# Graph layer and mixture-of-experts layer on one core: the prologue's order of work changed

**Profiler page.** How to read it: one execution, slowest core, us unless ns; L and a number is a source line. 1 busy time by engine, 2 the same in 40 slices (tenths; PEclk the granted TensorE clock), 3 DMA queues, 4 the chain that set the end, 5 groups by cost and what they waited for, 6 DMA issues and landing times.

```text
span 655.5 us, 10719 instructions
## 1 busy us (share of the span) xinstructions
PE 555.8 (85%) x3842; PEld 435.9 (67%) x3843; DVE 413.9 (63%) x805; ACT 316.7 (48%) x579; POOL 251.2 (38%) x219
## 2 busy tenths in 40 slices
PE   4776877799999999999999999925999999999900
PEld 2666767656756766766666665725989998889800
DVE  5866574687369777976986131589566664554541
ACT  2573766533252125124322300558776766777671
POOL 4450222203016005100700331025567877778763
PEclk9997899999899999999999999965999999999955
DMA  8160600020020310211122113779688989899995
GB/s 259 54 161 1 192 1 1 1 75 1 1 64 2 95 48 12 84 48 49 49 77 65 39 58 96 262 236 304 139 172 183 186 167 193 187 205 198 165 185 76
DMA packets 40302, 71.91 MB, mean 110 GB/s; under 512 B 10313, under 2 KB 14545, under 8 KB 39714
## 3 DMA queue, kind: packets, MB, share of 16 engines
q0 software_dynamic: 12704, 29.22, 22.6%
q1 hardware_dynamic: 26257, 37.34, 19.3%
q10 hardware_dynamic: 1288, 4.66, 2.4%
HBM read 46.07 MB, written 26.69 MB: 111 GB/s over the span
## 4 chain that ended last, share of the span: by engine, by line
PE 50%; DMA 13%; DVE 12%; POOL 10%; ACT 7%; issue 6%; SPq 1%; ACTq 0%; POOLq 0%; DVEq 0%
PE psum L1414 26%; PE psum L1398 9%; PE psum L1451 7%; POOL out_x L601 6%; DMA out_x<-y,target_i 6%; PE psum L1330 3%; POOL xg L594 3%; DVE hot_key L1047 2%; DMA slot_rows<-edge_pairs,start_i 2%; DVE hot_lo L1047 2%; DMA xg<-xt_d,token_i 2%; DMA b_now<-in_L_ffn_b 2%; DVE xT_rest L891 1%; DVE stat L861 1%; ACT y L823 1%
## 5 line engine op out<-in xcount | busy, mean ns | idle before, releaser
L663 ACT ACTIVATE counts<-psum 128x400 bf16<-128x400 f32 x125 | 62.6, 504 | 163.2 <-PE psum L1398 162.9
L1047 DVE TENSOR_TENSOR hot_key<-iota_key,key_w 128x1200 f16<-128x1200 f16 x125 | 105.7, 845 | 47.3 <-PE psum L1398 47.3
L1414 PE MATMUL psum<-counts,z_hi 125*128 125x500 bf16 x400 | 101.8, 375 | 1.6 <-ACT h L687 1.6
L601 POOL DMA_INDIRECT out_x<-y,target_i x54 | 88.5, 1639 | 36.3 <-SPq L480 15.0
L1414 PE MATMUL psum<-counts,z_lo 125*128 125x500 bf16 x400 | 101.5, 377 | 0.0
L1398 PE MATMUL psum<-hot_key,hot_lo 128*128 128x200 f16 x750 | 84.3, 250 | 15.6 <-DVE hot_lo L1047 14.9
L1398 PEld LDWEIGHTS psum<-hot_key,hot_lo 128*128 128x128 f16 x750 | 65.2, 98 | 39.0 <-issue 18.8
L566 POOL TENSOR_TENSOR h_lo<-h,h_hi 128x500 fp32r<-128x500 f32 x16 | 23.5, 1499 | 169.5 <-ACT h_hi L694 169.5
L1047 DVE TENSOR_TENSOR hot_lo<-iota_lo,lo_w 128x768 f16<-128x768 f16 x125 | 83.5, 668 | 0.0
L1414 PEld LDWEIGHTS psum<-counts,z_lo 125*128 125x128 f16 x400 | 39.3, 98 | 45.7 <-issue 1.1
L594 POOL DMA_INDIRECT xg<-xt_d,token_i x54 | 57.4, 1063 | 31.2 <-issue 15.5
(11 more groups left out here) (252 smaller groups left out, 1149.9 us busy)
## 6 DMA issues: line engine op xcount, KB each, us to landing
w_raw<-in_L_ffn_W SPq DMA_DIRECT2D x16, 512.0 KB, 6.8
b_now<-in_L_ffn_b SPq DMA_DIRECT2D x27, 256.0 KB, 4.9
x_res<-in_x SPq DMA_DIRECT2D x20, 224.0 KB
out_x<-x SPq DMA_DIRECT2D x20, 224.0 KB
xt_d<-xt SPq DMA_DIRECT2D x20, 224.0 KB
x_in<-in_x SPq DMA_DIRECT2D x2, 1120.0 KB
W_raw<-in_L_gnn_W ACTq DMA_DIRECT2D x2, 1024.0 KB, 5.4
out_x<-in_x SPq DMA_DIRECT2D x1, 1536.0 KB, 11.7
```

What stands on the lines that cost most here:

```text
L601: pool.indirect_dma_start(out=out[:, :], in_=y[:, k % YB, i], in_offset=None, out_offset=bass.IndirectOffsetOnAxis(ap=target_i[:, 2 * k + ...
L663: act.activation(counts[:, it % 2, :, place:place + W], psum[:, WIN + w % 2, 0:MW].rearrange("p (w h) -> p h w", w=W), ACT.Copy).then_inc( ...
L1047: ins = dve.tensor_tensor(hot[:, w % RING].rearrange("p s (n two) -> p s n two", two=2), iota[:].rearrange("p (o n two) -> p o n two", o=1 ...
L1414: ins = mm(psum[:, AGG + c, 0:GN], half[:, t, c * 128:(c + 1) * 128], counts[0:P, g % 2, t], start=(t == 0 and n == 0), stop=(t == T - 1 a ...
```

**Starting point.**

| what | value |
|---|---|
| time, median of 3 | 658.34 us (656.91 to 659.75) |
| profiled execution | 657.24 us, span 655.5 us |
| busy: PE, DVE, ACT, POOL | 555.8, 413.9, 316.7, 251.2 us |
| PE busy from 140 to 160 us | 20.00 of 20.00 us, granted clock 1.00 |
| PE busy from 200 to 400 us | 199.06 of 200.00 us, granted clock 1.00 |
| PE busy from 400 to 500 us | 78.69 of 100.00 us, granted clock 0.86 |

**Task.**

```python
agg = jax.ops.segment_sum(x[src], dst, num_segments=N_NODES)   # x here is _layernorm(x)
h = (1.0 + eps) * x + agg
h = jax.nn.relu(h @ W1 + b1)
out = h @ W2 + b2
...
x = x + _L0_gnn_ref(_layernorm(x, axis=-1), edge_index, ...)
x = x + _L0_ffn_ref(_layernorm(x, axis=-1)[None], ...)[0]
# _L0_ffn_ref: softmax gate over 8 experts, top 2, gelu(x @ W1[e] + b1[e]) @ W2[e] + b2[e], weighted and added
```

**Patch.** The normalised rows `xn` are written by ScalarE in the order in which they are read, and the transposes read every fourth column. On TensorE and VectorE, W1's absolute sums go ahead of the search for the largest destination; the gate's own weights come later. The two passes that find the high part of `src` become three passes of ScalarE. The first batches of statistics are of two tiles each. `ROWS_AT` and `FLAG_AT` are one tile later. After the flag, the one-hots of a tile are made ahead of the subtraction for the next. TensorE gets nine extra matmuls, into a bank that nothing reads, around the first transposes. The load of the last five tiles is issued by ScalarE's queue instead of SyncE's. Left out below: three constants of GpSimd for the new passes, `least16` put into other memory, and a semaphore merged into `tables`.

```diff
@@ -53,9 +53,9 @@
 HALF = T // 4
-BATCHES = ((0, 1), (1, 3), (3, 6), (6, 10), (10, 15), (15, 20))
+BATCHES = ((0, 2), (2, 4), (4, 6), (6, 10), (10, 15), (15, 20))
 ZF = 4
-ROWS_AT, FLAG_AT, ROWS_FIRST = 5, 7, 4
+ROWS_AT, FLAG_AT, ROWS_FIRST = 6, 8, 4
 GATE_UP = 11
...
@@ -412,8 +415,6 @@
 
-            sp.wait_ge(S["xn_ready"], 2 * HALF)
-            load_rows(sp, 5)
             sp.dma_start(b1_col[:], gb1.rearrange("(k p) -> p k", p=128), allow_slow_non_contiguous=True).then_inc(S["late_in"], 16)
...
@@ -636,8 +640,8 @@
                     act.wait_ge(S["xn_turned"], t - 2)
-                act.activation(xn[:, t % 3].rearrange("p (c q) -> p c q", c=KC), x_in[:, t % (2 * HALF)].rearrange("p (q c) -> p c q", c=KC),
-                               ACT.Identity, scale=rstd1[:, t:t + 1], bias=shift1[:, t:t + 1]).then_inc(S["xn_ready"], 1)
+                act.activation(xn[:, t % 3], x_in[:, t % (2 * HALF)], ACT.Identity, scale=rstd1[:, t:t + 1], bias=shift1[:, t:t + 1])\
+                   .then_inc(S["xn_ready"], 1)
 
...
@@ -708,23 +712,29 @@
 
+            act.wait_ge(S["src_in"], 32)
+            step(act.activation(pairs_sb[:, :, 1], src_i[:], ACT.Identity, scale=1.0 / T, bias=half_down[:]))
+            step(act.activation(pairs_sb[:, :, 1], pairs_sb[:, :, 1], ACT.Identity, bias=turn_up[:]))
+            act.activation(pairs_sb[:, :, 1], pairs_sb[:, :, 1], ACT.Identity, bias=turn_down[:]).then_inc(S["sources_ready"], 1)
+            roots(0)
             first_high(0)
-            roots(0)
             first_high(1)
...
             normal_columns(0)
-            roots(1)
             normal_rows(1)
...
                     normal_columns(t + 1)
-                for b in range(2, len(BATCHES)):
-                    if t == max(BATCHES[b][0] - 3, 1):
+                for b in range(1, len(BATCHES)):
+                    if t + 2 == BATCHES[b][0]:
                         roots(b)
...
                     normal_rows(t + 2)
+                if t + 2 == 2 * HALF:
+                    act.wait_ge(S["xn_ready"], 2 * HALF)
+                    load_rows(act, 5)
                 split_z(t)
...
@@ -830,26 +840,22 @@
             dve.wait_ge(S["wg_in"], 16)
-            step(dve.scalar_tensor_tensor(Wg_abs[:], Wg_sb[:], -1.0, Wg_sb[:], ALU.mult, ALU.max))
-            dve.tensor_scalar(Wg_abs[:], Wg_abs[:], LEAST, None, ALU.max).then_inc(S["wg_abs_ready"], 1)
-            dve.wait_ge(S["dst_in"], 32)
-            dst_v = dst_i[:].rearrange("p (c e) -> p c e", c=CPP)
-            step(dve.tensor_reduce(spans[:, 1], dst_v, AX.X, ALU.max))
-            dve.wait_ge(S["ident_ready"], 1)
-            dve.scalar_tensor_tensor(wide[:].rearrange("p (c q) -> p c q", c=CPP), spans[:, 1].rearrange("p (c o) -> p c o", o=1).broadcast_to([P, CPP, P]),
-                                     -float(MID), ident[0:P, 0:P].rearrange("p (o q) -> p o q", o=1).broadcast_to([P, CPP, P]), ALU.add, ALU.mult)\
-               .then_inc(S["spans_wide"], 1)
-
+            dve.scalar_tensor_tensor(Wg_abs[:], Wg_sb[:], -1.0, Wg_sb[:], ALU.mult, ALU.max).then_inc(S["wg_abs_ready"], 1)
             dve.wait_ge(S["w1_in"], 16)
...
                 dve.scalar_tensor_tensor(W1_abs[:, k], W1_raw[:, k], -1.0, W1_raw[:, k], ALU.mult, ALU.max).then_inc(S["w1_abs_ready"], 1)
-
-            def edge_sources():
-                dve.wait_ge(S["src_in"], 32)
-                step(dve.tensor_scalar(lo_part, src_i[:], 1.0 / T, 0.5 / T - 0.5, ALU.mult, ALU.add))
-                step(dve.tensor_scalar(lo_part, lo_part, ROUND, ROUND, ALU.add, ALU.subtract))
+            dst_v = dst_i[:].rearrange("p (c e) -> p c e", c=CPP)
+
+            def largest():
+                dve.wait_ge(S["dst_in"], 32)
+                step(dve.tensor_reduce(spans[:, 1], dst_v, AX.X, ALU.max))
+                dve.wait_ge(S["ident_ready"], 1)
+                dve.scalar_tensor_tensor(wide[:].rearrange("p (c q) -> p c q", c=CPP), spans[:, 1].rearrange("p (c o) -> p c o", o=1).broadcast_to([P, CPP, P]),
+                                         -float(MID), ident[0:P, 0:P].rearrange("p (o q) -> p o q", o=1).broadcast_to([P, CPP, P]), ALU.add, ALU.mult)\
+                   .then_inc(S["spans_wide"], 1)
 
             def edge_keys():
+                dve.wait_ge(S["sources_ready"], 1)
                 step(dve.scalar_tensor_tensor(edge_a[:].rearrange("p c e -> p (c e)"), lo_part, -float(T), src_i[:], ALU.mult, ALU.add))
...
@@ -896,7 +902,7 @@
             def centre_gate():
-                dve.wait_ge(S["wg_summed"], 1)
+                dve.wait_ge(S["wg_summed"], 2)
                 total = psum[:, WIN + 1, 0:NE].rearrange("p (o e) -> p o e", o=1).broadcast_to([128, KC, NE])
...
@@ -947,50 +953,51 @@
 
-            centre_gate()
-            find_chunk(0)
+            largest()
+            statistics(0)
             invert_scale()
             scale_weights(0)
-            statistics(0)
             scale_weights(1)
...
             scale_weights(3)
+            centre_gate()
             first_low(0)
             first_low(1)
-            find_chunk(1)
             low_columns(0)
+            edge_keys()
             statistics(1)
             scales(1)
-            edge_sources()
             low_columns(1)
-            edge_keys()
+            find_chunk(0)
+            find_chunk(1)
+            low_columns(2)
             statistics(2)
-            low_columns(2)
             scales(2)
+            low_columns(3)
             scale_back()
             find_starts()
-            low_columns(3)
             statistics(3)
+            low_columns(4)
             scales(3)
-            low_columns(4)
             compare_edges(0)
...
             compare_edges(1)
+            low_columns(6)
             smallest()
-            low_columns(6)
             close_rows()
+            low_columns(7)
             dve.wait_ge(S["flaws_done"], 1)
             dve.tensor_scalar(flag_i[:], psum[0:1, WIN, 510:511], 1.0, None, ALU.min).then_inc(S["range_ready"], 2)
-            dve.wait_ge(S["tables"], 2)
+            dve.wait_ge(S["tables"], 3)
             for k in range(SL):
...
                 if k == 1:
-                    low_columns(7)
+                    low_columns(8)
             dve.wait_ge(S["rows_used"], SL)
-            low_columns(8)
             statistics(4)
+            low_columns(9)
             scales(4)
...
@@ -1096,10 +1103,10 @@
             for t in range(FLAG_AT + 1, T):
+                for w in range(counted(t - 1), counted(t)):
+                    one_hots(w)
                 if t + 1 < T:
                     low_columns(t + 1)
-                for w in range(counted(t - 1), counted(t)):
-                    one_hots(w)
                 if t == 11:
...
@@ -1277,21 +1284,27 @@
             for k in range(KC):
-                mm(psum[:, WIN + 1, 0:NE], ones[:].broadcast_to([128, 128]), Wg_sb[:, k], start=(k == 0), stop=(k == KC - 1))
+                ins = mm(psum[:, WIN + 1, 0:NE], ones[:].broadcast_to([128, 128]), Wg_sb[:, k], start=(k == 0), stop=(k == KC - 1))
+            ins.then_inc(S["wg_summed"], 1)
+            mm(psum[:, WIN], part16[0:1].broadcast_to([1, 128]), least16[:], start=True, stop=False)
+            for n, k in enumerate((0, 2, 1, 3)):
+                pe.wait_ge(S["w1_abs_ready"] if k < 2 else S["w1_abs_too"], n // 2 + 1)
+                ins = mm(psum[:, WIN], part16[:].broadcast_to([128, 128]), W1_abs[:, k], start=False, stop=(n == KC - 1))
+            ins.then_inc(S["w1_summed"], 1)
             pe.wait_ge(S["wg_abs_ready"], 1)
+            mm(psum[:, WIN + 1, NE:2 * NE], part16[0:1].broadcast_to([1, 128]), least16[:, 0:NE], start=True, stop=False)
             for k in range(KC):
-                ins = mm(psum[:, WIN + 1, NE:2 * NE], ones[:].broadcast_to([128, 128]), Wg_abs[:, k], start=(k == 0), stop=(k == KC - 1))
+                ins = mm(psum[:, WIN + 1, NE:2 * NE], ones[:].broadcast_to([128, 128]), Wg_abs[:, k], start=False, stop=(k == KC - 1))
             ins.then_inc(S["wg_summed"], 1)
...
             ins.then_inc(S["spans_spread"], 1)
-            mm(psum[:, WIN], part16[0:1].broadcast_to([1, 128]), least16[:], start=True, stop=False)
-            for n, k in enumerate((0, 2, 1, 3)):
-                pe.wait_ge(S["w1_abs_ready"] if k < 2 else S["w1_abs_too"], n // 2 + 1)
-                ins = mm(psum[:, WIN], part16[:].broadcast_to([128, 128]), W1_abs[:, k], start=False, stop=(n == KC - 1))
-            ins.then_inc(S["w1_summed"], 1)
+
+            def stay_warm(n):
+                for k in range(n):
+                    mm(psum[:, SM + 1], part16[:].broadcast_to([128, 128]), W1_abs[:, k % KC], start=True, stop=True)
 
...
@@ -1305,7 +1318,7 @@
                 for c in range(KC):
-                    ins = pe.transpose(psum[:, SM + t % 2, c * P:(c + 1) * P], xn[:, t % 3, c * 128:(c + 1) * 128], ident[0:P, 0:P])
```

(19 more changed lines are left out.)

**Estimate beforehand.** TensorE, at 4.4 us a tile, was to bound the opened loop; gains of 12 + 4.5 + 4, minus 2 for the stride and 1 for the last statistics, made 17.5 us: 640 us, range 632 to 649.

**After the run.** Run time went down by 2.7%.

The changed kernel takes 639.89 us (median of 4; 639.78 to 641.05) against 658.24 us before, a ratio of 0.9732 with a 95% interval of 0.9705 to 0.976: 18.4 us less. The profiled execution took 639.89 us, with a span of 638.1 us.

The account below looks back on a forecast made before the run.

Parts of the forecast that it names:

- The open loop: Ten tiles between 70.75 and 128.98 us: one-hots ahead of VectorE's subtraction recover 12 of TensorE's 14 us idle time.
- ScalarE not the bound: Tile stretch: ScalarE's load is 3.96 us a tile, below TensorE's 4.4; its row falls from 1312 to 598 ns.
- The stride in the transposes: Transposes now reading every fourth column: at most 0.16 us more a tile, 2 us in all.
- One more tile in the wait for the edge rows: Ahead of the ten-tile stretch: one more tile fills TensorE's wait for the edge rows' gather, 4 to 5 us gained.
- a faster start with a shorter tail ahead of the sums: First tile's shorter products, partly lost in the edge-row wait, and the tail before the sums: about 4 us gained.
- The last statistics: Subtracted from the gain for the last statistics: 1 us.
- The feared loss of TensorE's clock later on: Work between 200 and 400 us, at granted clock 0.86, would take 32 us more, some 672 us; slower given 0.03.

**Why the prediction was right, and where its terms were not.**

The forecast was 640 us with a range of 632 to 649, and 639.89 us were measured. The main cause was named: with VectorE's subtraction for the next tile standing ahead of the one-hots, the turn of a tile, ScalarE's copy, the subtraction, the one-hots, the windows and the next tile's products followed one another in a ring of 5.79 us. One round of it in the kernel before, with VectorE's wait and the one-hots behind it:

```profile
77.43 0.59 PE L1308 MATMUL psum<-ident,xn 125*128 125x125 f32 x4
78.06 0.59 ACT L646 ACTIVATE xT_top<-psum 128x500 f16<-128x500 f32 x1 [0.81 <-PE psum L1308]
78.68 0.68 DVE L891 TENSOR_TENSOR xT_rest<-psum,xT_top 128x500 f16<-128x500 f32 x1 [2.79 <-ACT xT_top L646]
79.27 0.77 DVE L1047 TENSOR_TENSOR hot_key<-iota_key,key_w 128x1200 f16<-128x1200 f16 x1
...
81.82 0.68 PE L1398 MATMUL psum<-hot_key,hot_lo 128*128 128x200 f16 x6 [0.49 <-DVE hot_lo L1047]
82.33 1.05 PE L1330 MATMUL psum<-W_hi,xT_top 128*125 128x256 f16 x8
```

Changing that one order in the kernel before took it from 658.8 to 642.69 us, 16.1 us less; undoing it alone in the changed kernel gave 664.61 us, slower than before the change. So opening the ring is nearly the whole outcome. For the rest of the change there remain 0.9766 against 0.9732 of the time before, between this edit alone and the whole, with intervals that overlap. But the sum came out through terms that missed on both sides, so part of its closeness is luck.

- **The open loop, put at 12 us: too small.** The prediction took 12 of the 14 us in which TensorE stood idle, with 4.4 us a tile as the floor. With the order alone changed a tile takes 4.12 us, and ten tiles went from 58.46 to 42.18 us, 16.3 us less. TensorE's busy time in them fell from 44.41 to 41.52 us. So 13.4 us of the gain are idle time and 2.9 us are time that the trace had booked as busy. Of the 4.3 us of the miss, 1.4 are what the prediction held back, and 2.9 are the floor, which was read as TensorE's busy time divided by ten. That 4.4 contains the ends of runs of matmuls that stand before idle time: eight products are shown with 1.05 us, and the next eight start 0.89 us after them. When the idle time goes, those ends are covered by the next run, so the idle share understates what closing the gaps gives. VectorE's load was put too low as well, at 3.5 us a tile; in the open loop it was busy 4.1. In the kernel before, two runs of products of a tile and the windows' first run behind the gap:

```profile
77.86 1.05 PE L1330 MATMUL psum<-W_lo,xT_top 128*125 128x256 f16 x8
78.75 1.05 PE L1330 MATMUL psum<-W_hi,xT_rest 128*125 128x256 f16 x8
80.66 0.68 PE L1398 MATMUL psum<-hot_key,hot_lo 128*128 128x200 f16 x6 [0.86 <-DVE hot_lo L1047]
```

- **ScalarE not the bound: right.** The prediction had ScalarE's row fall by 0.7 us, to 598 ns, and TensorE, not ScalarE, as the largest load of the open loop. ScalarE fell from 1312 to 817 ns a row and not to the 598 ns of a dense read of PSUM, and it made no difference to the time: with the turned read put back into the changed kernel the time was 640.32 us.
- **The stride in the transposes, put at up to 2 us: too large.** Nine turns cost 5.8 us strided and 5.3 dense, 0.06 us a tile. The bound was taken from one turn of W2, 0.75 us in the chain; the others took 0.67.
- **One more tile in the wait for the edge rows (4 to 5 us) and a faster start with a shorter tail ahead of the sums (4 us): smaller, and then spent again.** The first tile's products got 0.9 us shorter (4.48 us instead of 5.34). But tile 1 (tiles count from 0) starts 1.9 us later than before (28.31 against 26.39 us), behind the later chunk search, and tile 5 still 0.8 us later (42.54 against 41.75). Only from tile 6 on, behind the wait for the edge rows, is the changed kernel ahead, by 2.7 us (49.77 against 52.43), and one more tile fits in ahead of TensorE's next wait. The tail from tile 19 to the sums got 0.2 us shorter. Against the kernel with the order alone changed, tile 10 starts 5.9 us earlier (69.39 against 75.31 us) and the sums at the same time (119.74 against 119.77). So the profiles show no net worth of these parts in the stage that they touch. By the medians it would be 2.8 us (642.69 and 639.89), by the ratios to the kernel before 2.2 us, with overlapping intervals.
- **The last statistics, put at 1 us: too small, and this is where the lead went.** The prediction had 1 us for five tiles' statistics. A third window and these statistics fall on tile 12, which takes 7.21 us; with three windows of 0.51 us and a tile's 3.15 us it would take 4.7. VectorE then waits 2.44 us for ScalarE's square root of the variances, which the change puts one tile later while VectorE asks for it at the same tile as before, and tile 13 takes 5.74 us instead of 4.17. These two tiles lose 4.1 us; in the kernel with the order alone changed tile 12 loses 1.0. That the later root makes the second of these losses is borne out by the kernel with the order changed and the flag later: there the root stayed at its old tile, VectorE has no such wait, and tile 13 takes 4.12 us, though tile 12 has three windows too. Two windows more are left at tile 10 (1.0 us), one more wait for ScalarE's copy of the counts costs 0.7, tile 10 itself 0.4 and the stride 0.5: 5.7 of the 5.9 us of the lead. In the kernel before, the ring's idle time hid all but 0.54 us of the same statistics (6.33 us for that tile instead of 5.79).

In the changed kernel this is VectorE's wait, with the one-hots that stand behind it:

```profile
87.74 0.19 DVE L876 RECIPROCAL rstd<-std 125x5 f32<-125x5 f32 x1 [2.44 <-ACT std L637]
...
88.05 0.78 DVE L1054 TENSOR_TENSOR hot_key<-iota_key,key_w 128x1200 f16<-128x1200 f16 x1
```

- **The feared loss of TensorE's clock later on did not come.** The prediction had a denser start costing up to 32 us of granted clock in the sums. From the sums' start to 384 us TensorE is busy 262.17 of 264.26 us at a granted clock of 0.99, before it was 261.64 of 264.22 us at 0.99.

What stays open is whether the other parts are worth anything, and which. The flag one tile earlier gave 642.4 us, the nine extra matmuls left out 642.7 us, and the later flag put on the kernel with the order alone 642.24 us, where ScalarE waited 6.93 us for the statistics of a square root that stands too early for it. Each of these medians lies 2.4 to 2.8 us above the whole change, the ratios to the kernel before 1.1 to 2.0 us, and each ratio has an interval that overlaps with that of the whole change. That the parts add up, or that they need one another, is not shown. The new order of W1 and the gate, ScalarE's passes over `src`, the first batches and the queue of the last load were not tried alone.

**What to carry to other kernels.**

Where every engine has idle time and the clock is full, follow one item round the engines: an engine's work that needs nothing of the ring but stands behind a member of it closes the ring, and moving it ahead of that member opens it. Here the move took 16 us off, and the engine's waits went with it. Take as the floor of a step the time between the starts of its matmuls in a stretch without gaps, not TensorE's busy time in a stretch with them. A lead won ahead of a full stage was lost here to the lumps of that stage: when the loop opens, VectorE goes from 3.5 to 4.1 us a tile, and statistics that used to hide no longer do.

**What the runs showed of the hardware.**

With the order alone changed, VectorE was busy 40.92 of 42.18 us in ten tiles, after 34.94 us for the same work before. Its instructions had got longer: the lesser one-hots, 128 rows of 768, took a mean of 776 ns instead of 550. The timeline of the changed kernel shows where: one of them, 0.55 us elsewhere, took 1.51 us while GpSimd subtracted two operands in SBUF:

```profile
71.25 1.67 POOL L557 TENSOR_TENSOR z_lo<-z,z_hi 125x512 f16<-125x512 f32 x1 [1.15 <-ACT z L660]
...
71.82 1.51 DVE L1054 TENSOR_TENSOR hot_lo<-iota_lo,lo_w 128x768 f16<-128x768 f16 x1
```

The Trainium skill, "GPSIMD Engine Reference", section "Specifications", says that GpSimd shares its SBUF interfaces with VectorE and that they contend when a VectorE instruction has two SBUF inputs; these rows agree, with 0.96 us lost on one instruction. Five of the lesser one-hots took 1.51 us in those ten tiles and two of the greater 1.73 instead of 0.77: 0.96 us each, 6.7 us in all, where the same stretch of the kernel before has one such case. The two engines met in the kernel before as well. But there the one-hot had begun 0.02 to 0.03 us earlier and kept its 0.55 us, and GpSimd's subtraction took 1.54 us instead of the 1.16 it takes with no one-hot beside it:

```profile
81.13 0.55 DVE L1047 TENSOR_TENSOR hot_lo<-iota_lo,lo_w 128x768 f16<-128x768 f16 x1
81.15 1.54 POOL L553 TENSOR_TENSOR z_lo<-z,z_hi 125x512 f16<-125x512 f32 x1 [4.25 <-ACT z L656]
```

So in these traces the open loop costs more VectorE time than the closed one because the two engines meet at other moments, and VectorE is then often the one that takes longer.

A read of every fourth float32 (16 bytes apart) cost ScalarE 1316 ns instead of 817 for 512 elements, and TensorE's weight loads a mean of 208 ns instead of 140 (nine tiles each, with the loads of other tiles in between), while the turns of a tile grew by only 0.06 us. The Trainium skill, "SBUF — State Buffer", section "Door 1: The DMA port swizzle", says that SBUF has lines of 16 bytes and that each access that crosses to a new line pays a penalty. The rows of both engines agree with it, though no run here tried another stride. On TensorE little of the longer loads shows in the turns.
